# A two-layer graph network: a table row read into registers behind each group instead of two rows behind every second

## The edit

Each register set holds four words instead of eight, and the row of the next group is read behind each group, alternately from the front and the back of the table: four loads of four words in a round of four groups instead of two of eight, on VectorE and on TensorE. The position in the table is advanced right behind each load, so that the block number that the one-hot takes from it is corrected by four.

```diff
--- before.py
+++ after.py
@@ -467,7 +467,7 @@
             pe.wait_ge(s_set, 1)
             give(pe, s_mm[0], s_mm[1], s_T, s_T2, s_cnt)
             until = pe.alloc_register("pe_until")
-            front, back = ([pe.alloc_register(f"pe_{v}{k}") for k in range(8)] for v in ("front", "back"))
+            front, back = ([pe.alloc_register(f"pe_{v}{k}") for k in range(4)] for v in ("front", "back"))
             c, par, fin, turn, ga, gb = (pe.alloc_register(f"pe_{v}") for v in ("c", "par", "fin", "turn", "ga", "gb"))
             hot, bank_n, dense_n, more, at_row, fin_x, wins, lin, slot_at = (
                 pe.alloc_register(f"pe_{v}") for v in ("hot", "bank_n", "dense_n", "more", "at_row", "fin_x", "wins",
@@ -510,12 +510,14 @@
                 pe.reg_add(c, c, 1)
                 next_bank()
 
-            def four_rows(row, at):
-                pe.load(row, tab[0:1, bass.ds(pe.snap(at, min_val=0, max_val=(NGG - 2) * 4), 8)])
+            def next_row(i):
+                at = (ga, gb)[i % 2]
+                pe.load(row_of(i), tab[0:1, bass.ds(pe.snap(at, min_val=0, max_val=(NGG - 1) * 4), 4)])
+                pe.reg_add(at, at, -4 if i % 2 else 4)
 
             def row_of(i):
 
-                return (front[0:4], back[4:8], front[4:8], back[0:4])[i]
+                return (front, back)[i % 2]
 
             def chunk_row():
                 pe.load([more], tabh[0:1, bass.ds(pe.snap(at_row, min_val=1, max_val=2 * (NH + NW) - 1), 1)])
@@ -528,12 +530,7 @@
                     with pe.Fori(pe.snap(lo, min_val=1, max_val=NW), pe.snap(hi, min_val=1, max_val=NW)):
                         pair(l, i, nb, 1)
                 pair(l, i, nb, 0)
-                if i == 0:
-                    four_rows(back, gb)
-                    pe.reg_add(gb, gb, -8)
-                if i == 3:
-                    pe.reg_add(ga, ga, 8)
-                    four_rows(front, ga)
+                next_row((i + 1) % R)
                 if builds:
                     chunk_row()
 
@@ -674,8 +671,8 @@
 
             def layer(l, dense, last):
                 pe.reg_mov(ga, 0)
-                pe.reg_mov(gb, 4 * (NGG - 2))
-                four_rows(front, ga)
+                pe.reg_mov(gb, 4 * (NGG - 1))
+                next_row(0)
                 pe.reg_mov(c, 1)
                 pe.reg_mov(par, 0)
                 pe.reg_mov(fin, 0)
@@ -838,7 +835,7 @@
             give(v, s_ad[0], s_ad[1], s_bank, s_dbank, s_kept)
 
             until, at_tile = (v.alloc_register(f"v_{q}") for q in ("until", "at_tile"))
-            front, back = ([v.alloc_register(f"v_{q}{k}") for k in range(8)] for q in ("front", "back"))
+            front, back = ([v.alloc_register(f"v_{q}{k}") for k in range(4)] for q in ("front", "back"))
             c, par, fin, ga, gb, wp, wq, need = (
                 v.alloc_register(f"v_{q}") for q in ("c", "par", "fin", "ga", "gb", "wp", "wq", "need"))
             hot, hb, more, at_row, at_base, hadd, xdone, fdone, wins, fb, kept, slot_at = (
@@ -914,18 +911,20 @@
                 v.reg_mov(wq, wp)
                 v.reg_mov(wp, w)
 
-            def four_rows(row, at):
-                v.load(row, tab[0:1, bass.ds(v.snap(at, min_val=0, max_val=(NGG - 2) * 4), 8)])
+            def next_row(i):
+                at = (ga, gb)[i % 2]
+                v.load(row_of(i), tab[0:1, bass.ds(v.snap(at, min_val=0, max_val=(NGG - 1) * 4), 4)])
+                v.reg_add(at, at, -4 if i % 2 else 4)
 
             def row_of(i):
 
-                return (front[0:4], back[4:8], front[4:8], back[0:4])[i]
+                return (front, back)[i % 2]
 
             def mark_groups(l, i, nb, w, later, free):
 
                 at = (2 * (i % 2) + later) * OH
-                g = (ga, gb)[i % 2]
-                blk = v.snap(g, min_val=0, max_val=(NGG - 2) * 4) + (G0 * GB - C0 + (4 if i in (1, 2) else 0))
+                g = v.snap((ga, gb)[i % 2], min_val=-4, max_val=NGG * 4)
+                blk = g + (G0 * GB - C0 + (4 if i % 2 else -4))
                 v.wait_ge(s_mm[l], free)
                 v.scalar_tensor_tensor(
                     out=ohf[:, at:at + nb * WN].rearrange("p (b n) -> p b n", n=WN),
@@ -950,17 +949,11 @@
                         v.reg_add(need, c, 1)
                 cv = v.snap(c, min_val=1, max_val=NG * NW + 1)
                 mark_groups(l, i, nb, v.snap(first, min_val=0, max_val=NW - 1), 0, cv)
-                if i == 0:
-                    four_rows(back, gb)
-                if i == 3:
-                    v.reg_add(ga, ga, 8)
-                    four_rows(front, ga)
+                next_row((i + 1) % R)
                 if builds:
                     chunk_row()
                 add_product(l, cv)
                 step(first)
-                if i == 3:
-                    v.reg_add(gb, gb, -8)
 
             def mark_blocks(n, base, table, to):
 
@@ -1101,8 +1094,8 @@
 
             def layer(l, dense):
                 v.reg_mov(ga, 0)
-                v.reg_mov(gb, 4 * (NGG - 2))
-                four_rows(front, ga)
+                v.reg_mov(gb, 4 * (NGG - 1))
+                next_row(0)
                 v.reg_mov(c, 1)
                 v.reg_mov(par, 512)
                 v.reg_mov(fin, 0)
```

## What the kernel has to compute

```python
def reference(x, src, dst, ...):
    def _sage_conv(x, src, dst, W_l, b_l, W_r):
        msgs = x[src]
        agg = jax.ops.segment_sum(msgs, dst, num_segments=N_NODES)
        deg = jax.ops.segment_sum(jnp.ones((src.shape[0],), x.dtype), dst, num_segments=N_NODES)
        mean = agg / jnp.maximum(deg, 1.0)[:, None]
        return mean @ W_l + b_l + x @ W_r
    h = jax.nn.relu(_sage_conv(x, src, dst, W1_l, b1, W1_r))
    h = jax.nn.relu(_sage_conv(h, src, dst, W2_l, b2, W2_r))
    return _layernorm(x + h @ W3 + b3, axis=-1)
```

## Baseline

| | |
|---|---|
| time, median of 3 runs | 3371.2 us (3368.59 to 3377.81) |
| the profiled execution | 3374.05 us, span 3372.2 us |
| TensorE matmul busy | 2800.1 us (83%) |
| GpSimd busy | 2414.6 us (72%) |
| VectorE busy | 1461.6 us (43%) |
| chain that ended last | PE 34%, POOL 23%, issue 16%, DVEq 12%, DMA 8%, DVE 6% |

### One profiled run, no edit

One profiled execution on the slowest core, in us unless ns is written; L12 is line 12 of the kernel. 1 busy time (PEld: TensorE's weight loads), 2 busy tenths in 40 slices (PEclk: granted clock), 3 DMA queues, 4 the chain that ended last, 5 costly groups with the idle time before them and its releaser, 6 DMA issues.

```text
span 3372.2 us, 61431 instructions
## 1 busy us (share of the span) xinstructions
PE 2800.1 (83%) x13209; PEld 2323.7 (69%) x13210; DVE 1461.6 (43%) x3300; ACT 484.8 (14%) x1411; POOL 2414.6 (72%) x2455
## 2 busy tenths in 40 slices
PE   4787899899899899778866778889879888879876
PEld 3555677677677677667755567778767767768765
DVE  5666555555555555433333333333333333333332
ACT  2001011111011111001110111112112112212122
POOL 4765676677677677667757777777777777777775
PEclk7889999999999999989988889989999989999988
DMA  4443577577667768777765657757757757757743
GB/s 115 126 133 114 158 231 229 181 215 232 203 209 234 220 198 247 226 216 221 213 194 168 193 162 213 217 171 223 214 166 228 223 167 220 220 164 227 220 129 105
DMA packets 496456, 653.01 MB, mean 194 GB/s; under 512 B 184190, under 2 KB 414580, under 8 KB 493141
## 3 DMA queue, kind: packets, MB, share of 16 engines
q0 software_dynamic: 117504, 321.02, 32.3%
q1 hardware_dynamic: 298036, 254.07, 24.7%
q10 hardware_dynamic: 80800, 76.82, 7.5%
HBM read 581.29 MB, written 70.40 MB: 193 GB/s over the span
## 4 chain that ended last, share of the span: by engine, by line
PE 34%; POOL 23%; issue 16%; DVEq 12%; DMA 8%; DVE 6%; SPq 1%; ACT 0%; PEld 0%; PEldq 0%; ACTq 0%; POOLq 0%
POOL ring L418 23%; PE ps L505 20%; DMA ring<-z_rows,scol 5%; PE ps L576 4%; PE psY L620 3%; DVEq L918 2%; PE psY L609 2%; DVE oh L972 2%; DVEq L938 2%; PE psB L550 1%; DVE acc L908 1%; DVE oh L930 1%; DMA scratch<-in_x 1%; DVEq L915 1%; PE psY L653 1%
## 5 line engine op out<-in xcount | busy, mean ns | idle before, releaser
L505 PE MATMUL ps<-ring,oh 128*125 128x257 f32 (+1 forms) x6416 | 1629.7, 406 | 406.3 <-DMA ring<-z_rows,scol 215.5
L505 PEld LDWEIGHTS ps<-ring,oh 128*125 128x125 f32 x6416 | 1251.7, 200 | 693.7 <-issue 495.6
L418 POOL DMA_INDIRECT ring<-in_x,scol x1224 | 1202.8, 983 | 535.8 <-issue 345.6
L418 POOL DMA_INDIRECT ring<-z_rows,scol x1224 | 1211.2, 990 | 396.5 <-issue 359.8
L930 DVE SCALAR_TENSOR_TENSOR oh<-dcol,cf,iota 128x500 f32<-128x500 int16 x802 | 594.3, 741 | 1126.2 <-PE ps L505 865.4
L576 PE MATMUL ps<-scratch 128*125 128x257 f32 (+1 forms) x2000 | 475.4, 384 | 12.4 <-issue 9.5
L576 PEld LDWEIGHTS ps<-scratch 128*125 128x125 f32 x2000 | 452.8, 294 | 28.6 <-issue 16.1
L908 DVE TENSOR_TENSOR acc<-ps,acc x806 | 339.8, 422 | 276.5 <-issue 238.2
L550 PE MATMUL psB<-oh 128*128 (+1 forms) x540 | 162.3, 393 | 89.0 <-DVE oh L972 87.8
L1238 ACT COPY work<-psY 125x256 f32<-125x256 f32 x100 | 37.2, 372 | 1357.8 <-PE psY L609 1357.8
L1273 ACT ACTIVATE work<-psT 128x250 f32<-128x250 f32 x100 | 38.0, 380 | 1226.7 <-PE psT L671 1226.7
(11 more groups left out here) (120 smaller groups left out, 1114.7 us busy)
## 6 DMA issues: line engine op xcount, KB each, us to landing
scratch<-counts SPq DMA_DIRECT2D x200, 312.5 KB
scratch<-in_x SPq DMA_DIRECT2D x114, 512.0 KB, 5.0
scratch<-z_rows SPq DMA_DIRECT2D x114, 512.0 KB, 4.1
counts<-scratch SPq DMA_DIRECT2D x25, 1250.0 KB
work<-in_x ACTq DMA_DIRECT2D x200, 125.0 KB
ring<-in_x,scol POOLq DMA_INDIRECT x1224
ring<-z_rows,scol POOLq DMA_INDIRECT x1224, 3.5
scratch<-in_x SPq DMA_DIRECT2D x114, 128.0 KB, 6.4
```

The lines of the kernel that those rows point to most:

```text
L418: pool.indirect_dma_start(ring[:, slot, b, 0:D], None, rows_dram, bass.IndirectOffsetOnAxis(scol[:, n - C0:n - C0 + 1], 0)).then_inc(rows[ ...
L505: mm = pe.matmul(psA[0:WN, bass.ds(bank, W)], oh[:, 2 * (slot % 2) + later, b, :], ring[:, slot, b, 0:W], start=(b == 0), stop=(b == nb - 1))
```

## Timing with the edit

New time over old: 1.0046, so close to no change.

The changed kernel takes 3385.71 us (median; 3376.5 to 3396.63), the kernel before in the same series 3370.13 us (3354.45 to 3385.78): 15.6 us slower, a ratio of 1.0046 with a 95% interval of 1.0037 to 1.0055. The profiled execution is one of the shorter ones, with a span of 3375.6 us, so that the two spans differ by only 3.4 us. The traces are therefore read here for durations and places, and the sizes come from the timed runs.

The account below looks back on a forecast made before the run. It took layer 1 to be bound by TensorE and VectorE's instruction stream, layer 2 largely by GpSimd's gathers. It summed 3371 + 30 (layer 1) + 4 (layer 2) = 3405, rounded down to 3402 us, range 3374 to 3432.

Parts of the forecast that it names:

- Slower, by VectorE's added loads: VectorE, mostly layer 1: about 304 new loads make the kernel slower, 3402 us; chance of slower 0.77.
- The words of a load are nearly free: VectorE's loads: four words take about 550 ns, 45 ns less than eight; the 308 old loads give back about 14 us.
- A new load is as exposed as an old one: VectorE, layer 1: another 152 loads lay 57 us more on the chain; less shorter words and gathers' absorption, 30 us.
- The cut from 57 to 30: Layer 1: about 4 us off for shorter words, the rest for some absorption by GpSimd's gathers.
- The advance of the position cost nothing in the sum: VectorE's stream: the forecast's sum has no term for advancing the table position.
- Layer 2 absorbs nearly all: Layer 2, 42% of chain in GpSimd's gathers: the load's 11 us share, doubled and partly absorbed, adds 4 us.
- TensorE's own loads cost nothing: TensorE: its loads don't show among the chain's lines, so its doubled loads add nothing to the sum.
- Both engines have slack at the groups that get a new load: Rival, VectorE and TensorE: only the shorter loads at old places show, 3365 us, not slower; no separate chance given.

## Looking back

### Why the prediction was right in its direction and twice too large

The main cause: the change makes VectorE's instruction stream longer in layer 1, and there TensorE and behind it GpSimd wait for that stream. With VectorE's part of the change alone the kernel took 3383.9 us against 3369.0 before, and with nothing but VectorE's two eight-word loads of a round split into four of four words at their old places it took 3386.0 us against 3372.0. That is 14.0 of the change's 15.6 us (3370.1 to 3385.7 us). TensorE's wait for the one-hots that VectorE builds for the counts in layer 1 went from 79.7 us to 90.8 with the whole change and 92.5 with VectorE's part alone. With VectorE's four-word loads made one-word loads, which lengthens its stream in layer 1 by some 300 us, that wait was 204 us, GpSimd's wait for TensorE went from 162 to 426 us, and the kernel took 3615.5 us.

- **Slower, by VectorE's added loads: right.** The kernel with the split loads has only their number doubled, and it is nearly as slow. The doubling brings register work with it, though: 10 of its 27 us of added stream in layer 1.
- **The words of a load are nearly free, and a four-word load takes at least about 550 ns, 45 less than an eight-word one: wrong.** It took 339 ns at least, against 596. The estimate stood between the shortest two-word load, 530 ns, and the shortest eight-word load, 596 ns. VectorE's loads of one length come in two groups some 0.2 us apart, and this compares the longer group of the one with the shorter of the other; 550 is near the longer group of the four-word loads, which has a median of 568. Over all records a new load took 511 ns and an old one 894. Twice the loads were therefore 312 us of stream instead of 275, 37 us more, where the estimate implies 153 us more by the shortest durations (612 x 0.55 against 308 x 0.596).
- **A new load is as exposed as an old one, 0.37 us each in layer 1, 57 us in all, cut to 30 for the shorter words and the gathers: this is the term that was mis-sized; it measured about 15 us.** The old loads' share of the chain was carried over to the new ones as if each were nearly as long. In the changed kernel the load's share of the chain in layer 1 is 3.7%, after 3.5% before, some 0.20 us for each of 305 loads. What layer 1's stream really gained is about 28 us, 9 from reads of the tables and 19 from register work, and time in the amount of about half of that was lost. The cut from 57 to 30 had no row behind it either, so that the forecast came even this near is in part luck. The terms add up to 3405 us; it was stated as 3402.
- **The advance of the position cost nothing in the sum: a term left out.** It went from 152 x 142 ns to 610 x 85 ns on VectorE, 30 us more over both layers, in the same stream as the loads. What it costs by itself wasn't tried.
- **Layer 2 absorbs nearly all: right, and more than forecast.** Of the 4 us expected none shows: from first to last gather 1582.8 us before and 1582.6 us after. Even with one-word loads on VectorE, when the whole kernel took 3615.5 us, it was 1575.3 us. In the changed kernel GpSimd's gathers are 46% of layer 2's chain and VectorE's load 0.3%.
- **TensorE's own loads cost nothing: right for the loads.** The forecast read it from their absence in the chain's lists, which are cut off after a dozen lines; the runs bear it out. With TensorE's 612 four-word loads made 1528 one-word loads of 299 ns the time stayed at 3385.9 us. TensorE's part of the change alone gave 3373.7 against 3369.0 us (ratio 1.0007 to 1.0033), which isn't explained.
- **Both engines have slack at the groups that get a new load, 3365 us: wrong on VectorE in layer 1.** But where the load stands does matter: behind the add instead of in front of it the same loads, with layer 1's stream as long, gave 3379.0 us against 3372.0, about half of the loss. Why half, and whether the add or the next one-hot is what was held up, wasn't tried.

### What to carry to other kernels

A register load's price has to be taken from all its records, and two loads compared within the same group: the minimum of one kind against the minimum of another misled by 200 ns here, and so would the medians. Ask of each stage whose stream the others wait for: 28 us more of VectorE's stream cost half as much time in layer 1, some 250 to 300 us more cost three quarters or more, and as much in layer 2 cost none; more loads on TensorE cost none at all. A test that adds a cost must be looked up in the trace, since work that nobody uses may be gone.

### What the runs showed of the hardware

A load from the table's row into registers steps with its words. On VectorE one word took at least 298 ns, four words 339, eight 596, so up to four words they are nearly free, some 14 ns each, and eight are 257 ns more than four. TensorE's four-word load had a median of 333 ns and its eight-word load 594. No run tried five to seven words, so where the step lies is open. The Trainium skill, "DMA: Bandwidth & Descriptors", section "Latency and other measured facts", gives a floor of about 600 ns for such a load; the eight-word load is at it, and the shorter ones are well below, so here the measurement decides.

On VectorE each length has a second group of records, some 0.2 us longer, with medians of 539 ns for one word, 568 for four and 819 for eight. In the changed kernel the loads that go forward through the table are mostly in the shorter group (242 of 306 below 400 ns) and those that go backward mostly in the longer (170 of 306 between 540 and 600 ns). With one-word loads it is almost only the first load of a row that takes some 540 ns, and of the eight-word loads split in two hardly ever the second half. The two-word load of the count table, 535 ns (median) in the changed kernel, lies at the longer group, while TensorE's one-word load of the same table took 309 ns, and TensorE's loads of the table rows show one group. What puts a load into the longer group wasn't tried.
